# A two-layer adaptive-norm block on one core: the opening of the fast-weight stage rearranged

## The edit

The opening does only what chunk 0's gates need. Group 0's four tiles are turned and modulated chunk by chunk; group 1 (chunks 2 and 3) is normalized before step 0 and turned and modulated behind step 0's gates. The loads are reordered. The two `make_rows` go into step 0, one at the old place of the second, one at its end. The norms of the first weights (`start_sums`), the sums of groups 2 and 3 and a normalization go from the opening into step 0 on DVE. GpSimd scales the keys by the rates needed first ahead of `hidden`. TensorE gets 26 products of constants ahead of its first real work. The `Exp` of the second rates and its table load move ahead of the second root of the state. The guard of the second layer's gates moves behind GpSimd's step 1.

```diff
+    def turn_chunk(self, pe, t, kt, out):
+        pe.wait_ge(self.xn_done, PAIRS * t + PAIRS)
+        for i in range(PAIRS):
+            mm = self.k.nc.tensor.transpose(out[:, P * i:P * i + P], self.xn[0][:, PAIRS * t + i, P * kt:P * kt + P], self.k.eye[:])
+        mm.then_inc(self.turned, 1)
+    def modulate_chunk(self, act, t, src):
+        act.wait_ge(self.turned, 2 * t + 1)
+        for to, view, scale, shift in self.chunk_views(t, 0, src):
+            op = self.k.nc.scalar.activation(to, view, ACT.Identity, scale=scale, bias=shift)
+        op.then_inc(self.taken, 1)
...
 # TensorE, step
-                pe.wait_ge(s["qkv_taken"], 3 * (t + 1))
                 if first:
-                    first_norm.wait_halves(pe, 3, 1)
+                    first_norm.wait_halves(pe, 2, 2)
                     pe.wait_ge(w_in, STATE_IN)
                 gates(t)
                 if first:
+                    first_norm.turn(pe, 1, 0, bank[NORM_PLACES[0]])
+                    pe.wait_ge(rates.step, 1)
+                    first_norm.turn(pe, 1, 1, bank[NORM_PLACES[1]])
                     project_qk(1, 1)
-                    project_v(1)
...
                 for i in range(PAIRS):
                     gradient(1, i, kl2, dhbm)
                 if first:
+                    pe.wait_ge(first_norm.taken, 3)
+                    project_v(1)
                     pe.wait_ge(s["qkv_acted"], 5)
...
-                        mods.make_rows(pe, 1)
+                        pe.wait_ge(first_norm.half_taken, 3)
+                        mods.make_rows(pe, 0)
...
                     project_qk(t + 2, 1, [0])
+                    if first:
+                        pe.wait_ge(rates.step, rates.OPS + 1)
+                        mods.make_rows(pe, 1)
...
                     turn_weight(t, 4)
+                    if first:
+                        mods.turn(pe, 1)
...
 # TensorE, opening
+            def warm(n):
+                for _ in range(n):
+                    nc.tensor.matmul(bank[7][:, 0:P], k.ones[:], k.ones[:], start=True, stop=True)
+            warm(14)
             mods.make_first(pe)
-            mods.make_rows(pe, 0)
+            warm(12)
             pe.wait_ge(k.eye_in, 16)
-            for g in range(2):
+            for t in range(2):
                 for kt in range(KT):
-                    first_norm.turn(pe, g, kt, bank[NORM_PLACES[g][kt]])
-            mods.turn(pe, 0)
+                    first_norm.turn_chunk(pe, t, kt, bank[CHUNK_PLACES[t][kt]])
             pe.wait_ge(qkv_in, 16)
             first_norm.wait_halves(pe, 1, 1)
             project_qk(0, 0)
             project_qk(0, 1)
-            pe.wait_ge(mods.rows_taken, 1)
+            project_v(0)
+            first_norm.wait_halves(pe, 2, 2)
             rates.project_first(pe)
-            pe.wait_ge(mods.taken, 5)
-            project_v(0)
-            pe.wait_ge(s["qkv_acted"], 1)
-            project_qk(1, 0)
             pe.wait_ge(s["qkv_acted"], 3)
             turn_v(0, 0)
-            pe.wait_ge(first_norm.taken, 2)
             turn_qk(0, 0, 1)
             turn_qk(0, 1, 3)
-            pe.wait_ge(rates.step, 1)
+            project_qk(1, 0)
             step(0, first=True)
...
 # ScalarE, step 0, behind the gradients
+                    if first and n == 1:
+                        silu_v(1)
...
                 if first:
+                    rates.exponential(act, 1)
+                    load_table(ACT.Sqrt)
                 root_state(0)
                 if first:
-                    rates.exponential(act, 1)
+                    mods.take_rows(act, 1)
                 load_table(ACT.Silu)
...
 # DVE, step 0
                 backward(t, first)
                 if first:
+                    first_norm.modulate_half(dve, 1, bank[NORM_PLACES[1]])
+                    for m in range(3):
+                        start_sums(m)
                     dve.wait_ge(s["qkv_acted"], 4)
                     square_qk(1, 0, (0, 1, 2, 3))
+                    first_norm.sums(dve, 2)
...
+                if first:
+                    first_norm.sums(dve, 3)
                 dve.wait_ge(s["g_columns"], t + 1)
...
                 if first:
                     start_norms()
+                    first_norm.normalize(dve, nc.vector, 3)
                     first_norm.modulate_half(dve, 2, bank[6])
...
 # DVE, opening
+            first_norm.sums(dve, 0)
+            mods.take_first(dve)
+            first_norm.normalize(dve, nc.vector, 0)
+            dve.wait_ge(mods.taken, 2)
+            for t in range(2):
+                first_norm.modulate_half_chunk(dve, t, bank[CHUNK_PLACES[t][1]])
             dve.wait_ge(k.eye_in, 16)
             nc.vector.tensor_copy(k.eye_bf[:], k.eye[:])
-            (the order of before: take_first, sums 0 and 1, normalize 0 and 1, ...)
             first_norm.sums(dve, 1)
             for i in range(PAIRS):
-                start_sums(i)
                 dve.wait_ge(s["qkv_acted"], i + 1)
                 square_qk(0, i, (0, 1, 2, 3))
+            for i in range(PAIRS):
+                norm_first(i)
+                scale_first(i)
             rates.start(dve, 0)
-            first_norm.normalize(dve, nc.vector, 2)
-            start_sums(2)
-            norm_qk(0)
+            first_norm.normalize(dve, nc.vector, 1)
             rates.ratio(dve, 0)
-            first_norm.sums(dve, 3)
             rates.finish(dve, nc.vector, 0, True)
             step(0, first=True)
+            mods.take_turned(dve, 1)
             rates.ratio(dve, 1)
...
 # GpSimd
+                if first:
+                    pool.wait_ge(rates.step, rates.OPS)
+                    rate_rows(0, kl2, 2, 2 * H)
+                hidden(t)
                 if first:
-                    first_norm.normalize(pool, nc.gpsimd, 3)
+                    rate_rows(0, kl0, 2, 0)
+                    rate_rows(0, vl1, 4, H)
+                    first_norm.root(pool, 2)
+                    first_norm.normalize(pool, nc.gpsimd, 2)
+                    first_norm.root(pool, 3)
...
-            for l in range(2):
-                mods.guard_gates(pool, l)
+            mods.guard_gates(pool, 0)
...
             step(1)
+            mods.guard_gates(pool, 1)
             pool.wait_ge(mods.gates_in, 16 * 4 * B)
...
 # the order of the loads
-            c, w(0,0), x0, w(0,1), x1, w(0,2), eye, w_qkv, w_lr, x2, x3, 4 x (state, weight), w(1,0..2), ...
+            c, w(0,0), x0, eye, w_qkv, w_lr, x1, 4 x (weight, state), x2, x3, w(0,1), w(0,2), w(1,0..2), ...
```

More of the change, by code:

```diff
@@ L121, in __init__ @@
         self.sign = k.norms_of.xn[:, 2:4, :].rearrange("p v d -> p (v d)")
-        self.size = spare
+        self.size = spare, k.gates[1][:, 0:2, :].rearrange("p b d -> p (b d)")
         self.c_in, self.first_in, self.silu_done, self.made, self.taken, self.step, self.rows_made, self.rows_taken, self.turned, \
@@ L194, in guard_gates @@
         g, at, n = self.k.nc.gpsimd, slice(2 * self.ROWS, 4 * self.ROWS), 5 * l
-        raw, sign, size = (x[at, :] for x in (self.rows[l], self.sign, self.size))
+        raw, sign, size = (x[at, :] for x in (self.rows[l], self.sign, self.size[l]))
         pool.wait_ge(self.rows_taken, l + 1)
@@ L263, in normalize @@
         eng.wait_ge(self.rstd_done, g + 1)
-        if g == 3:
+        if g > 1:
             eng.wait_ge(self.xn_done, 4 * g)
@@ L285, in views, with chunk_views @@
             yield to, view, k.scale1[0][:, s, b:b + 1], k.mod[0][:, h, b:b + 1]
+    def chunk_views(self, t, kt, src):
+        s, h, k = KT * SCALE_A + kt, KT * SHIFT_A + kt, self.k
+        for b in range(B):
+            yield self.chunks[:, kt, t, b, :], src[:, C * b:C * b + C], k.scale1[0][:, s, b:b + 1], k.mod[0][:, h, b:b + 1]
     def modulate(self, act, g, kt, src):
-        act.wait_ge(self.turned, 2 * g + kt + 1)
+        act.wait_ge(self.turned, 2 * (g + 1) + kt + 1)
         for to, view, scale, shift in self.views(g, kt, src):
@@ L293, in modulate_half, with modulate_half_chunk @@
     def modulate_half(self, dve, g, src):
-        dve.wait_ge(self.turned, 2 * g + 2)
+        dve.wait_ge(self.turned, 2 * (g + 1) + 2)
         for to, view, scale, shift in self.views(g, 1, src):
+            op = self.k.nc.vector.tensor_scalar(to, view, scale, shift, ALU.mult, ALU.add)
+        op.then_inc(self.half_taken, 1)
+    def modulate_chunk(self, act, t, src):
[3 more added lines that the diff above has]
+        op.then_inc(self.taken, 1)
+    def modulate_half_chunk(self, dve, t, src):
+        dve.wait_ge(self.turned, 2 * t + 2)
+        for to, view, scale, shift in self.chunk_views(t, 1, src):
             op = self.k.nc.vector.tensor_scalar(to, view, scale, shift, ALU.mult, ALU.add)
@@ L564, in gates @@
                 for i in range(PAIRS):
+                    if isinstance(t, int) and t == 0:
+                        pe.wait_ge(s["qkv_taken"], i + 2)
                     for hd in range(H):
@@ L787, in step @@
                         if n == 1:
```

(89 more changed lines are left out.)

27 lines of the change are left out of this document (15 added, 12 removed).

## What the kernel has to compute

```python
# modulation: c -> silu -> rows of 6 parts (shift, scale, gate; attention and ffn)
h = layernorm(x) * (1 + scale_a) + shift_a
qkv = silu(h @ W_qkv)                    # q, k divided by their norms
lr  = softplus(h @ W_lr + b_lr + BASE_LR_INV)   # three rates of each token
def step(carry, inp):                    # scanned over 8 chunks
    w0_, w1_, w2_ = carry
    gate, hb = ki @ w0_, ki @ w2_
    sg = silu(gate); hidden = sg * hb
    dhidden = vi @ w1_.transpose(0, 2, 1)
    dhbm, dgate = dhidden * sg, dhidden * hb
    dgba = silu_backprop(dgate, gate)
    w1g = newtonschulz5(einsum(hidden * lr1i, vi))
    w0g = newtonschulz5(einsum(ki * lr0i, dgba))
    w2g = newtonschulz5(einsum(ki * lr2i, dhbm))
    # w = w + wg, divided by its column norms, times the first column norms
    oi = silu(qi @ w0_) * (qi @ w2_) @ w1_
```

## The kernel as it stood

| | before |
|---|---|
| median of 3 runs (lowest to highest) | 1006.84 us (1006.31 to 1008.95) |
| the profiled execution: time, span | 1007.32 us, 1005.5 us |
| PE, DVE, ACT, POOL busy share | 95%, 69%, 57%, 46% |
| mean granted TensorE clock | 0.997 |
| PE busy in 0 to 5, 5 to 10, 10 to 15 us | 0.00, 3.55, 2.33 us |
| PE busy in 15 to 20, 30 to 35 us | 3.78, 2.72 us |
| granted clock in 30 to 35, 35 to 40 us | 0.93, 0.73 |
| loads landing in 5 to 30 us | 350 to 394 GB/s |

### One profiled run, no edit

The page is one execution under the profiler, slowest core; times in us unless marked ns, Lnnn a source line. Parts: engine busy times, 40 slices in busy tenths (PEclk is TensorE's granted clock), DMA queues, the critical chain, the costliest instruction groups (busy, mean ns, idle before and its releaser), DMA issues.

```text
span 1005.5 us, 24659 instructions
## 1 busy us (share of the span) xinstructions
PE 955.2 (95%) x9502; PEld 720.0 (72%) x9502; DVE 688.8 (69%) x2051; ACT 572.4 (57%) x1531; POOL 465.6 (46%) x425
## 2 busy tenths in 40 slices
PE   5898999999999999999999999999999999999988
PEld 3676787787786755575656769686878687868646
DVE  4888988988989832213223686876787678777884
ACT  3667888888888842212223465565565556555541
POOL 1684131240551811101002666775677567779720
PEclk9999999999999999999999999999999999999999
DMA  9223000000000002900002331322132222211202
GB/s 313 76 69 132 2 0 0 0 0 0 0 2 1 2 1 63 324 1 1 1 1 60 77 64 44 74 63 56 43 75 54 57 51 67 61 44 43 95 3 86
DMA packets 32811, 52.94 MB, mean 53 GB/s; under 512 B 7760, under 2 KB 17744, under 8 KB 31824
## 3 DMA queue, kind: packets, MB, share of 16 engines
q1 hardware_dynamic: 32720, 51.69, 18.6%
HBM read 22.57 MB, written 2.10 MB: 25 GB/s over the span
## 4 chain that ended last, share of the span: by engine, by line
PE 46%; DVE 8%; ACT 3%; issue 2%; POOL 1%; DMA 0%; SPq 0%; DVEq 0%; POOLq 0%
PE quad L2155 9%; PE quad L1744 8%; PE quad L2114 8%; PE quad L2058 6%; PE quad L2174 5%; PE quad L2188 4%; DVE act_probs L2513 2%; DVE wq_wo L2528 2%; ACT act_probs L2411 2%; PE quad L2252 1%; DVE x_pairs L2545 1%; PE quad L2122 1%; PE quad L1631 1%; PE quad L2077 1%; ACT hT L1644 1%
## 5 line engine op out<-in xcount | busy, mean ns | idle before, releaser
L2767 POOL TENSOR_TENSOR act_probs<-act_probs,rden 128x512 f32<-128x512 f32 (+3 forms) x128 | 169.3, 1329 | 102.9 <-DVE rden L2533 102.8
L2411 ACT ACTIVATE act_probs<-act_probs,neg_max 128x256 f32<-128x256 f32 (+3 forms) x256 | 141.1, 553 | 84.2 <-DVE neg_max L2513 83.8
L2114 PEld LDWEIGHTS quad<-hT,ug_queries 128*128 128x128 f32 x1024 | 122.6, 192 | 14.0 <-issue 7.7
L2114 PE MATMUL quad<-hT,ug_queries 128*128 128x128 f32 x1024 | 124.6, 275 | 1.0 <-DVE act_probs L1759 0.5
L1744 PE MATMUL quad<-hT,ug_raw_switch 128*128 128x512 f32 x256 | 113.9, 595 | 0.0
L1759 DVE SCALAR_TENSOR_TENSOR act_probs<-quad,ws_up,silu_keys 128x512 f32<-128x512 f32 x32 | 24.0, 750 | 98.2 <-ACT silu_keys L1754 98.2
L1754 ACT ACTIVATE silu_keys<-quad,ws_gate 128x512 f32<-128x512 f32 x32 | 22.0, 687 | 118.6 <-PE quad L1744 118.6
L1744 PEld LDWEIGHTS quad<-hT,ug_raw_switch 128*128 128x128 f32 x256 | 47.5, 190 | 55.0 <-issue 54.8
L2155 PE MATMUL quad<-down_raw_out,ug_raw_switch 128*128 128x256 f32 (+3 forms) x256 | 80.0, 439 | 4.9 <-DVE neg_max L2513 4.9
L2155 PE MATMUL quad<-silu_keys,ug_raw_switch 128*128 128x256 f32 (+3 forms) x256 | 79.6, 439 | 3.5 <-DVE neg_max L2513 2.7
L2533 DVE RECIPROCAL rden<-den 128x2 f32<-128x2 f32 x128 | 20.3, 158 | 82.4 <-ACT act_probs L2411 82.3
(11 more groups left out here) (343 smaller groups left out, 2370.9 us busy)
## 6 DMA issues: line engine op xcount, KB each, us to landing
rope_swapped<-gate SPq DMA_DIRECT2D x120, 64.0 KB, 2.0
ug_raw_switch<-gate SPq DMA_DIRECT2D x60, 128.0 KB, 2.3
ug_raw_switch<-in_wmod SPq DMA_DIRECT2D x4, 512.0 KB, 6.9
x_pairs<-in_x SPq DMA_DIRECT2D x4, 512.0 KB, 7.6
x_rows<-x_pairs SPq DMA_DIRECT2D x8, 256.0 KB, 4.6
wq_wo<-in_wq_nopeT SPq DMA_DIRECT2D x1, 2048.0 KB, 8.7
wq_wo<-in_wo SPq DMA_DIRECT2D x1, 2048.0 KB, 13.4
ug_queries<-in_switch_w SPq DMA_DIRECT2D x1, 2048.0 KB, 7.9
```

The costliest lines, as they stand in the source:

```text
L2114: mm = nc.tensor.matmul(out[:, P * i:P * i + P], w[:, kt, HP * half + i, :], in_order(k.hT[:, kt, b, cols], i), start=(kt == 0), stop=(kt ...
L2411: nc.scalar.activation(tile, tile, ACT.Exp, bias=neg_max[:, r, e:e + 1], scale=-1.0, accum_out=den[:, r, e:e + 1])\
L2767: nc.gpsimd.tensor_tensor(tile, tile, rden[:, t % RING, :].unsqueeze(2).to_broadcast([P, 2, cols]), ALU.mult)\
```

## On the chip

The edit hardly moved the run time (-0.42%).

| | before | after |
|---|---|---|
| median over 14 runs each (lowest to highest) | 1007.94 us (1006.31 to 1010.61) | 1003.89 us (1000.85 to 1005.76) |
| ratio | | 0.9958 (95%: 0.9946 to 0.9970) |
| the profiled execution: time, span | 1007.32, 1005.5 us | 1001.45, 999.6 us |
| first gates of step 0 | 34.08 us | 23.48 us |
| first gates of step 1 | 84.03 us | 75.12 us |

The change is faster by 4.05 us, 0.4%. I had forecast 6.5 us. The forecast of 1000.3 us was counted from 1006.84 us, the median of three runs of the kernel before; over the 14 runs above that median is 1007.94 us, so 1.1 us of the distance between 1000.3 and 1003.89 us lies in the starting point.

The account below looks back on a forecast made before the run. The prediction took the scan's first steps as a chain over all engines, bounded by step 0's gate start and length. Terms 8.5 - 3 + 1 = 6.5 us gained, carried to the end: 1000.3 us, between 997 and 1003.3.

Parts of the forecast that it names:

- The opening: Before step 0's gates: first turn at 12.5 us instead of 17.53, gates at 25 to 26 instead of 34.08, 8 to 9 us earlier.
- Step 0: First scan step, 50 us in the trace: 3 us longer from added DVE work, about 1 us given back by the Exp.
- the table: End of step 0 on ScalarE: the Exp goes into a 3.30 us pause ahead of a 1.28 us table load, about 1 us back.
- the moved work: DVE in step 0: takes over about 8 us of work from the opening, of which 3 us stay on the path.
- Carried unchanged to the end: From step 0 to the kernel's end: the 6.5 us gained is kept whole, giving 1000.3 us.
- The rival that half-clock stretches merely move to the end: Second layer, rival from the experiments: half-clock stretches leave step 0 and cost more there; no chance given.
- late loads of the state: Opening, part of the slow case: the state's loads are late, so the gates start only 5 us earlier; no separate chance.
- a wait for the late gate rows: Step 2, part of the slow case: GpSimd's wait for these rows holds the step by 3 us; no separate chance.
- My worst case: Opening to step 2: 8 us DVE work stays, gates only 5 us earlier, 3 us wait; 1011 us; slower by over 0.3%: 0.04.

## Afterwards

### Why the prediction met the gain at step 1 by luck and missed what reaches the end

The main cause of the 4.05 us: the first gates stand at 23.48 instead of 34.08 us, 10.6 us earlier. About 4.2 us of that are paid back in step 0, which holds the work that the opening gave up, and some 2.1 to 2.9 us in the second layer, as idle time of TensorE. Of these, 1.5 and 2.1 us (in two traces of the kernel after) are three stops in which TensorE waits for its own instructions, because its code now falls differently into the blocks of 256 in which instructions are loaded. That leaves 3.5 to 4.3 us.

- **The opening, forecast at 8 to 9 us, measured 10.6.** The mechanism was as forecast: the second load brings the first tokens, four tiles are normalized instead of eight, the big product of rows is out of the way. The first turn came at 11.39 us (I had 12.5). I had left out that TensorE ran its opening products at 1.2 GHz: I had the first modulation made at 9.7 us whatever the order, and it was made at 8.2 us, in 1.85 instead of 3.55 us, behind the constants' products. With those products taken out of the change the gates stood at 24.71 us, so order brings 9.4 and the warm engine 1.2 us. The Trainium skill ("TensorE: Matmul & The Clock Gate", Part 1) says that the lower rate is the default and that activity releases it; the two durations of the same 16 products agree.
- **Step 0, forecast at 3 us longer less 1 us for the table, 2 us net, measured 1.7 in the traces, 4.2 like for like.** The trace of before has two stretches of half clock within step 0 (granted clock 0.73 in 35 to 40 us and 0.79 in 80 to 85 us). A kernel before that was only shifted by 52 tiny products had none in step 0 and took 47.4 instead of 49.95 us for it; after takes 51.64 us, also with none. So the moved work costs 4.2 us. DVE was busy 24.8 of 25 us in 30 to 55 us, where before it had 20.1 us of work in 35 to 60 us, and TensorE waited 1.56 us for `g_rows`. I had let 5 of DVE's 8 us vanish, partly in pauses; the pauses I had seen were 2.6 us. ScalarE's Exp did go into its pause and gave back the 1 us forecast (2.24 instead of 3.21 us from the second root to the copy of the weights), so the moved work, put at 3 us on the path, was about 5 us (4.2 and the 1.0 given back; an estimate).
- **The sum up to step 1.** 10.6 less 4.2 is 6.4 us, by chance next to the 6.5 forecast: two terms missed by 2 us in opposite ways. The 8.9 us that the two traces show at step 1 hold 2.5 us of half-clock time that fell into before's step 0 and not into after's.
- **"Carried unchanged to the end" is the step that failed.** Through seven more steps and the feed-forward part it held to 0.01 us (8.91 us at 84, 8.92 at 560 us). In the second layer after gives back 3.0 us, and 4.2 in a second trace. TensorE's idle time for issue there is 3.6 and 4.4 us, against 1.5 before. The kernel before with nothing but 104 more TensorE instructions at its idle start has 3.7 us of it and lost 2.3 us at equal clock; the 26 products alone, put into before, gave 4.0 us. In three variants of the change with 1 or 257 instructions more than before (no shift, or one, within a block of 256) it was 2.1, 2.2 and 2.2 us. Eight traces in all: with a shift of 104 or 105 always 3.6 to 4.4, without one always 1.5 to 2.2 us. The difference lies in three stops that only the four shifted kernels have. The first two are 256 instructions apart, the third stands 7 times 256 behind the second, and each of the twelve ends 1.28 to 1.53 us after a block of instructions has landed.
- **How far the times bear this out.** The traces show the stops and their length, 1.5 to 2.5 us in a run; the times confirm their price only in part. At equal clock the kernel before shifted by 104 instructions lost 2.3 us, but the kernel before with the 26 products, which has the same shift, lost 0.4 us. The change without its products, in step with the blocks, was 0.8 us slower than the change, though its gates stood only 1.2 us later. The change with bf16 products, in step with the blocks, kept 7.18 of 7.85 us of lead in its trace, but its median of 1003.17 us was not under the 1002.48 us of the change itself; 1.07 us went into a later opening, and the rest lies within the spread. The clock correction itself is rough: it fits before well and after loosely (three runs of after at full clock took 1001.8, 1003.2 and 1003.2 us). The half-clock stretch at 968 us of after took 1.7 thousandths off the mean clock of its run, 1.5 us by the correction, but cost 0.45 us in the trace.
- **What stays open.** 0.6 to 0.7 us more issue stands at one place of the second layer (569 us, line 2218 of after) in every variant of the change, shifted or not. No block landed within 4 us before it, so it is not one of the stops for instructions. The other engines' programs are 4, 10 and 2 instructions longer too, and that was not tried. Why blocks that end elsewhere cause no stop is open as well.
- **The rival that half-clock stretches merely move to the end.** It is a part only. In the trace of after one stretch fell at about 968 us (granted clock 0.78 in 965 to 970 us) and cost some 0.5 us there. Over the runs the mean clock was 0.9974 after and 0.9967 before, so the clock gave the change 0.6 us and took nothing. The rivals of my forecast (late loads of the state, a wait for the late gate rows) did not happen: the gates had no wait for a load, and the lead does not move by 0.02 us through step 2. My worst case (all 8 us of DVE's work stay, the gates come only 5 us earlier, step 2 waits 3 us, the table gives back 1 us) was also added up wrongly: 1006.84 - 5 + 8 + 3 - 1 is 1011.8 us, not 1011.

The Trainium skill ("Runtime: NRT & Kernel Launch", section "Instruction fetch mechanics") says that instructions are loaded in blocks of 16 KiB, 256 instructions, ahead of use, and that crossing a block's end is "mostly hidden". The trace agrees on the size (16.4 KB a packet, 128 pairs between two stops). At most ends of blocks TensorE shows no wait for issue above 0.2 us, as it says. At three places where TensorE runs short instructions it is not hidden: 248 products at 26 ns each stopped for 0.37 to 0.85 and 0.23 to 0.78 us, and one more place for 0.9 to 1.1 us.

### What to carry to other kernels

Open a serial chain by what its first step needs, and move the rest, but count it as paid in full on an engine that is then busy all the time: pauses of 2.6 us did not hold 8 us of work. Before a gain of half a per cent is believed or refused, lay two traces beside each other and see how far the lead lasts, and put each run's granted clock beside its time; here one thousandth of clock was 0.87 us. Where an unrolled program changes its length, unchanged code behind it can gain or lose about 2 us by where the instruction blocks end (1.5 to 2.5 us of stops in these traces); filler products are instructions too. Such stops show as waits for "issue", and here they stood multiples of 256 instructions apart.

### What the runs showed of the hardware that was not expected

- The constants' products paid only together with the new order: alone they made before 3 us slower (ratio 1.0030, nearly all of it at a lower mean clock, 0.9937), in the change they were worth 1.2 us at the gates.
- With 94 one-column products in place of 9 full ones the clock fell at 11.4 us, right where the chain ran, though TensorE had work nearly all the time. That kernel in stretches of 5 us (columns: length, then PE, PEld, DVE, ACT and POOL busy in us with their instructions, granted clock, DMA share, GB/s):

```profile
10.00:15.00 5.00, 4.49 (x46) 3.48 (x43) 3.59 (x14) 2.47 (x8) 0.67 (x1) 0.64 1.08 359
15.00:20.00 5.00, 5.00 (x10) 2.25 (x9) 2.74 (x18) 0.75 (x2) 0.44 (x1) 0.67 1.10 358
```

- The granted clock that the profile shows for the very start is not what TensorE ran at: it reads 1.00 from 0 us in before, where 16 products of rows at 12.67 us took 3.64 us, and 1.92 us for the same 16 in the kernel before that had the constants' products ahead of them.
- While the scan's steps run as a loop of 962 TensorE instructions, 3.8 blocks, no block is loaded: the trace of before has none between 112 and 281 us, and one about every 14 us on average behind that.
- Three kernels of the six in the experiments had a mean clock of 0.994 against 0.997 in before, some 2.3 to 2.6 us of time by the line: before with filler products of either kind, and the change with one-column ones. Why the filler lowers the clock of later stretches was not found.
